# Cross attention with feed-forward: maxima seven steps ahead, small units regrouped, sixteen batches written out

**Profile.** One profiled execution on the slowest core, in us unless ns is written; L12 is line 12 of the kernel. 1 busy time (PEld: TensorE's weight loads), 2 busy tenths in 40 slices (PEclk: granted clock), 3 DMA queues, 4 the chain that ended last, 5 costly groups with the idle time before them and its releaser, 6 DMA issues. The chain is left out here.

```text
span 1312.5 us, 24885 instructions
## 1 busy us (share of the span) xinstructions
PE 1196.2 (91%) x6656; PEld 630.8 (48%) x6656; DVE 945.9 (72%) x1876; ACT 853.8 (65%) x1578; POOL 559.4 (43%) x546
## 2 busy tenths in 40 slices
PE   2789989999999989999999999989997986999998
PEld 1544444444444434444444444444443334788887
DVE  5369787777788777878787878787877635566664
ACT  2237767676767666767676767767675565576764
POOL 5063454546373736373746455454621123122221
PEclk9999999899999899999989999999999587999999
DMA  3254464545354453545453544464446201222221
GB/s 112 48 98 99 100 150 104 140 103 142 96 134 118 111 130 100 144 109 133 104 131 98 131 112 120 113 141 113 119 102 177 62 33 59 97 77 83 91 69 65
DMA packets 69974, 140.04 MB, mean 107 GB/s; under 512 B 16625, under 2 KB 20209, under 8 KB 67825
## 3 DMA queue, kind: packets, MB, share of 16 engines
q1 hardware_dynamic: 64576, 136.88, 39.9%
q10 hardware_dynamic: 5296, 2.11, 0.6%
HBM read 45.10 MB, written 34.08 MB: 60 GB/s over the span
## 5 line engine op out<-in xcount | busy, mean ns | idle before, releaser
L772 DVE TENSOR_REDUCE neg_max<-m_ps 128x1 f32<-128x512 f32 x1024 | 652.9, 682 | 186.5 <-PE m_ps L1004 164.3
L576 ACT ACTIVATE probs<-e_ps 128x512 f32<-128x512 f32 x1024 | 563.6, 604 | 261.9 <-PE e_ps L1015 224.9
L1004 PE MATMUL m_ps<-stacks 48*128 48x512 f32 x1024 | 405.2, 472 | 18.8 <-DVE neg_max L772 17.4
L1015 PE MATMUL e_ps<-stacks 50*128 50x512 f32 x1024 | 390.2, 461 | 28.6 <-DMA stacks<-m_parts 23.2
L1015 PEld LDWEIGHTS e_ps<-stacks 50*128 50x128 f32 x1024 | 163.9, 192 | 278.9 <-ACT probs L576 160.8
L1024 PE MATMUL pv_ps<-probs,v_ones 128*32 128x512 f32 x2048 | 286.6, 633 | 5.0 <-ACT probs L576 4.5
L1004 PEld LDWEIGHTS m_ps<-stacks 48*128 48x128 f32 x1024 | 167.0, 192 | 51.5 <-DVE neg_max L772 48.7
L443 POOL TENSOR_SCALAR rstd_k<-mv_k 128x4 f32<-128x4 f32 x16 | 3.7, 230 | 304.7 <-DVE mv_k L735 304.7
L652 ACT ACTIVATE stacks<-e_ps,b_col 128x512 fp32r<-128x512 f32 x64 | 44.3, 692 | 62.3 <-PE e_ps L1092 62.0
L1024 PEld LDWEIGHTS pv_ps<-probs,v_ones 128*32 128x32 f32 x2048 | 41.1, 110 | 87.8 <-issue 43.7
L475 POOL TENSOR_TENSOR parts<-full_kq,parts 128x512 fp32r<-128x512 f32 x60 | 77.1, 1285 | 9.1 <-POOL parts L473 0.5
(11 more groups left out here) (110 smaller groups left out, 1589.8 us busy)
## 6 DMA issues: line engine op xcount, KB each, us to landing
stacks<-parts SPq DMA_DIRECT2D x384, 128.0 KB, 3.8
ctx_scratch<-pv_sb SPq DMA_DIRECT2D x64, 256.0 KB, 3.4
kv_in<-in_ctx_dram SPq DMA_DIRECT2D x16, 512.0 KB, 6.5
x_in<-in_x_dram SPq DMA_DIRECT2D x16, 512.0 KB, 4.0
q_res<-ln_q SPq DMA_DIRECT2D x16, 512.0 KB, 4.6
ctx_raw<-ctx_scratch SPq DMA_DIRECT2D x32, 256.0 KB
inv_sum<-inv_scratch SPq DMA_DIRECT2D x32, 256.0 KB
r_scratch<-r_out SPq DMA_DIRECT2D x16, 512.0 KB, 4.0
```

What stands on the lines that cost most here:

```text
L576: act.activation(probs[:, s % 2, j, :], e_ps[ER.bank(("e", s, k))][:, :], ACT.Exp, scale=SCALE).then_inc(e_taken, 1)
L772: dve.tensor_reduce(neg_max[:, g % 2, col:col + 1], m_ps[MR.bank(unit)][:, :], AX_X, ALU.max, negate=True).then_inc(m_taken, 1)
L1004: pe.matmul(m_ps[MR.bank(unit)][:, :], q_rows[:, c * P:(c + 1) * P], k_rows, start=True, stop=True).then_inc(m_made, 1)
L1015: pe.matmul(e_ps[ER.bank(unit)][:, :], k_rows[:, c * P:(c + 1) * P], q_rows, start=True, stop=True).then_inc(e_made, 1)
```

**Timings so far.**

| what | value |
|---|---|
| time, median of 3 runs | 1305.18 us (1302.08 to 1315.98) |
| profiled execution: time, span | 1314.33 us, 1312.5 us |
| TensorE (PE) busy | 1196.2 us, 91% |
| VectorE (DVE) busy | 945.9 us, 72% |
| ScalarE (ACT) busy | 853.8 us, 65% |
| GpSimd (POOL) busy | 559.4 us, 43% |
| granted TensorE clock, mean | 0.965 |
| first addition of the position table (DVE), which the first transpose needs | from 7.71 us, 1.23 us long |
| score tiles L1015 | 1024, from 90.9 to 1078.7 us |

**Reference program.**

```python
q  = transpose(zt_prev + pos_enc);  kv = transpose(za + pos_enc)
q  = layer_norm(q, ln_q_g, ln_q_b); kv = layer_norm(kv, ln_kv_g, ln_kv_b)
Q, K, V = split(q @ Wq), split(kv @ Wk), split(kv @ Wv)
ctx = softmax(Q @ K^T / sqrt(16)) @ V        # per head, 512 x 512
r   = ctx @ Wo + q
h   = layer_norm(r, ffn_ln_g, ffn_ln_b)
out = transpose(gelu(h @ W1 + b1) @ W2 + b2 + r)
```

**Change tried.**

- Row maxima are made KC + 3 = 7 steps ahead in place of 6. Their transpose and split come at the end of a group's second step, in place of the middle of the third, and the transfer of the maxima in the third step in place of the fourth.
- The small units of preparation are regrouped: both halves of an input transpose in one step (1 for k, 3 for q), values at steps 2, 4, 5, 6, normalised tiles at 9 and 10, projections at 13 to 15, output projection at 11 and 12. VectorE's statistics and normalisation move with them.
- In the start, the input transposes no longer wait for the memset of ones in v_ones, and the split of the weights moves into the first batch's steps (ScalarE at step 4, VectorE at step 8). The layer norm vectors are loaded by SyncE.
- The first feed-forward tile is transposed in and out and evicted during the last attention batch. The last batch's context is scaled and projected one turn later in the feed-forward (B_INV, B_WO).
- All batches are written out on every engine; there is no attention loop left. The feed-forward loop stays, over turns 4 to 13 in place of 2 to 13.

The core of the diff:

```diff
 B_FIRST, B_LOOP, B_TAIL = -2, 2, 12
+B_INV, B_WO = 1, 2
...
-    LEAD = KC + 2
+    LEAD = KC + 3
...
+    IN_AT = {1: "k", 3: "q"}
+    V_AT = {2: 0, 4: 1, 5: 2, 6: 3}
+    OUT_AT = {9: "k", 10: "q"}
+    WO_AT = {11: 0, 12: 1}
+    P_AT = {13: ("k", 0), 14: ("k", 1), 15: ("q", 0)}
...
         e_places += [(("e", s, k), 0) for k in range(HG)]
-        m_places += [(("m", s, k), q_off) for k in range(2)]
-        if s % KC == 2:
-            m_places.append((("mt", s), int(s + 2 >= STEPS)))
-        m_places += [(("m", s, k), q_off) for k in (2, 3)]
+        m_places += [(("m", s, k), q_off) for k in range(HG)]
+        if s % KC == 1:
+            m_places.append((("mt", s), int(s + 3 >= STEPS)))
         if s == 0:
             e_places.append((("p", "q", 1), 1))
-        if 1 <= s <= 4:
-            e_places.append((("v", s - 1), 1))
-        if 4 <= s <= 7:
-            e_places.append((("in", "kkqq"[s - 4], s % 2), 2))
-        if s in (9, 12):
-            e_places += [(("out", "kq"[s // 12], t), 2) for t in range(CT)]
-        if s in (10, 11):
-            m_places.append((("wo", s - 10), -1))
-        if s >= 13:
-            e_places.append((("p", "kkq"[s - 13], (s - 13) % 2), 2))
+        if s in IN_AT:
+            e_places += [(("in", IN_AT[s], half), 2) for half in range(2)]
+        if s in V_AT:
+            e_places.append((("v", V_AT[s]), 1))
+        if s in OUT_AT:
+            e_places += [(("out", OUT_AT[s], t), 2) for t in range(CT)]
+        if s in WO_AT:
+            m_places.append((("wo", WO_AT[s]), -1))
+        if s in P_AT:
+            e_places.append((("p",) + P_AT[s], 2))
...
         def batches(eng, batch):
-            for b in range(B_FIRST, B_LOOP):
+            for b in range(B_FIRST, B):
                 batch(b, b % 2)
-            with eng.Fori(B_LOOP // 2, B_TAIL // 2) as i:
-                batch(2 * i, 0)
-                batch(2 * i + 1, 1)
-            for b in range(B_TAIL, B):
-                batch(b, b % 2)
 
         def turns(eng, turn):
-            turn(0, 0)
-            turn(1, 1)
-            with eng.Fori(1, B // 2 - 1) as i:
+            for b in range(B_WO + 2):
+                turn(b, b % 2)
+            with eng.Fori(B_WO // 2 + 1, B // 2 - 1) as i:
                 turn(2 * i, 0)
                 turn(2 * i + 1, 1)
...
                 def batch(b, par):
+                    if whole(b) and b == -1:
+                        for g in range(NG - 1):
+                            fill_stack(0, g, 0)
                     if on(b):
                         fill_stack(b, NG - 1, par)
                     if on(b - 1):
                         store_pv(b - 1, NG - 1)
                         load_ctx(b - 1)
-                        store_inverse(b - 1)
-                    if on(b + 1):
-                        fill_stack(b + 1, 0, 1 - par)
-                    if on(b):
-                        store_pv(b, 0)
-                    if on(b - 1):
-                        spread_inverse(b - 1)
                     if on(b + 3):
                         load(b + 3, "k")
                         load(b + 3, "q")
-                    if on(b + 1):
+                    if on(b - 1):
+                        store_inverse(b - 1)
+                    if on(b + 1) and not zero(b + 1):
+                        fill_stack(b + 1, 0, 1 - par)
+                    if on(b - 1):
+                        spread_inverse(b - 1)
+                    if on(b):
+                        store_pv(b, 0)
+                    if on(b + 1) and not zero(b + 1):
                         fill_stack(b + 1, 1, 1 - par)
                     if on(b):
                         store_pv(b, 1)
-                    if on(b + 1):
+                    if on(b + 1) and not zero(b + 1):
                         fill_stack(b + 1, 2, 1 - par)
                     if on(b - 1):
                         store_r(b - 1)
...
                 batches(sp, batch)
+                store_pv(B - 1, NG - 1)
                 load_r(2, 0)
-                store_pv(B - 1, NG - 1)
                 load_ctx(B - 1)
+                load_r(3, 1)
                 store_inverse(B - 1)
                 spread_inverse(B - 1)
+                store(0)
+                load_r(4, 0)
+                store(1)
+                load_r(5, 1)
+                store(2)
+                sp.wait_ge(r_stored, (B - 1) * DMA)
                 store_r(B - 1)
-                load_r(3, 1)
-                store(0)
-                with sp.Fori(1, B // 2 - 1) as i:
+                sp.wait_ge(r_stored, B * DMA)
+                with sp.Fori(2, B // 2 - 1) as i:
...
                     for s in range(STEPS):
                         if on(b):
                             exp(b, s, 0)
-                        if s % KC == 3:
+                        if on(b):
+                            exp(b, s, 1)
+                        if s % KC == 2:
                             place_max(b, s - 1)
                         if on(b):
-                            exp(b, s, 1)
                             exp(b, s, 2)
                         if s % KC == 0:
...
+                        if s in IN_AT and on(b + 2):
+                            take_tok(b, IN_AT[s], 0)
+                            take_tok(b, IN_AT[s], 1)
+                        if s == 4 and zero(b + 2):
+                            split_weights()
+                            act.wait_ge(vectors, 7 * DMA)
+                        if s in V_AT and on(b + 1):
+                            take_v(b, V_AT[s], 1 - par)
+                        if s in OUT_AT and on(b + 2):
+                            for t in range(CT):
+                                take_ln(b, OUT_AT[s], par, t)
+                        if s in P_AT and on(b + 2):
+                            take_proj(b, *P_AT[s])
+                        if is_last(b) and s == 12:
                             take_tok_f(0, 0)
                             take_tok_f(0, 1)
+                        if is_last(b) and s == 15:
+                            take_ln_f(0)
...
-                for dst, v in ((gq, ln_q_g), (bq, ln_q_b), (gk, ln_kv_g), (bk, ln_kv_b),
-                               (gf, ffn_g), (bf, ffn_b), (b2_col, b2)):
-                    act.dma_start(dst, v.rearrange("(t p) -> p t", p=P),
-                                  allow_slow_non_contiguous=True).then_inc(weights, DMA)
-                act.wait_ge(weights, 11 * DMA)
-                for n in "kqvo":
-                    for k in range(CT):
-                        to, of = w_split[n][:, 0, k, :], w_raw[n][:, k, :]
-                        if n in "kq":
-                            to = to.rearrange("p (t d u) -> p t d u", t=CT, d=D)
-                            of = of.rearrange("p (t u d) -> p t d u", t=CT, d=D)
-                        act.activation(to, of, ACT.Copy).then_inc(w_hi_done, 1)
+                act.wait_ge(consts, 2)
+                act.activation(rstd["q"][:, :], neg_half[:, :], ACT.Copy)
                 batches(act, batch)
                 take_pv(B - 1, NG - 1)
                 act.wait_ge(ffw_weights, 3 * DMA)
-                take_ln_f(0)
                 turns(act, turn)
...
                     prep, first = on(b + 2), zero(b + 2)
                     for s in range(STEPS):
                         row_max(b, s, 0)
+                        if prep and s in (2, 4):
+                            token_stats(b + 2, "kq"[s // 4], 0)
+                        if prep and s in (7, 8):
+                            normalise(b + 2, "q", 2 * s - 14)
                         row_max(b, s, 1)
-                        if s % KC == 2:
-                            split_max(b, s)
+                        if prep and s in (7, 8):
+                            normalise(b + 2, "q", 2 * s - 13)
                         if s in (0, 1) and zero(b + 1):
                             split_proj("q", s)
-                        if prep and s in (5, 7):
-                            token_stats(b + 2, "kq"[s // 7], 0)
-                        if prep and s in (6, 8):
-                            token_stats(b + 2, "kq"[s // 8], 1)
-                        if prep and s == 11:
-                            normalise(b + 2, "q")
                         row_max(b, s, 2)
+                        if prep and s in (2, 4):
+                            token_stats(b + 2, "kq"[s // 4], 1)
+                        if prep and s in (3, 5):
+                            mean_var(b + 2, "kq"[s // 5])
                         row_max(b, s, 3)
-                        if prep and s in (6, 8):
-                            mean_var(b + 2, "kq"[s // 8])
-                        if prep and s == 7 and early(b + 2):
-                            normalise(b + 2, "k")
+                        if s % KC == 1:
+                            split_max(b, s)
+                        if prep and s == 6 and early(b + 2):
+                            for c in range(KC):
```

(125 more changed lines are left out.)

33 lines of the change are left out of this document (10 added, 23 removed).

**Forecast.** The prediction took TensorE to bound the kernel where the change acts, busy for 61.67 of 65 us in attention. Its terms, 17 + 8 + 6 + 5 + 26 = 62 us, gave 1243 us, from 1205 to 1290.

**Effect.** Change in run time: -7.0%.

The changed kernel takes 1217.3 us as a median of four runs (1209.33 to 1221.4) against 1310.58 us before (1302.08 to 1327.1). The ratio is 0.9301, 95% interval 0.9214 to 0.9388: 7% faster, 93 us by the medians. Three executions (1327.1 us here and 1327.35 and 1403.56 us among the experiments) ran in a slower state of the chip; the ratios leave them out and the medians do not, and without the first the median before is 1305.18 us and the gain 88 us. The profiled execution took 1217.54 us, its span is 1215.8 us, the mean granted clock 0.980 against 0.965.

The account below looks back on a forecast made before the run.

Parts of the forecast that it names:

- only idle time and half clock could be won: Attention: TensorE's work stays the same; only its idle time and half-clock stretches can be won.
- a danger: Batches: paired transposes and evictions delay exponentials, VectorE's maxima come later; 1325 us; chance of slower by over 1% 0.10.
- Waits for the maxima's transfer: Middle of attention: starting the row maxima's transfer about 3 us earlier wins 17 us of TensorE's 23.2 us waits.
- Half clock within the batches: Near the middle of a batch: some falls to half clock go with the short waits before them, 8 us.
- Loop edges: Once per attention loop turn TensorE idles 1.1 us; writing the batches out takes away five such edges, 6 us.
- straight code free: Attention batches written out: fetching longer straight code should cost nothing visible.
- The start: Kernel start: 2 us from the first transpose's unneeded memset wait, 3 from moving the weight split; 5 us.
- The 2 us for the memset: Start: first transpose waited 10.6 us for an unneeded memset; its input is ready at 8.9 us, so 2 us.
- The end: From 985 to 1140 us: earlier feed-forward transpose and later last output projection win back half the idle and clock loss, 26 us.

**Why the prediction was right, and where its sum was not.**

The forecast was 1243 us, between 1205 and 1290, faster by 62 us; the measurement is 1217.3 us, faster by 93. The direction and the reasoning that only idle time and half clock could be won hold: the matmuls of batches 0 to 13 are the same 4912, and the batch fell from 62.9 to 58.4 us. The sum of the terms held too little, and one term was missing.

**The main cause: the regrouping of the small units.** With the places of the transposes, values, normalisations and projections put back, together with the order of transfers and of GpSimd's work that belongs to them, the changed kernel took 1262.07 us in place of 1217.3, and a batch of the former loop 61.1 us in place of 58.4. That is 45 us, about half of the 93: 9 in the start and 37 in batches 0 to 13, less about 2 in batches 14 and 15. The prediction held the regrouping only as a danger: that paired input transposes and two evictions in a step would hold up the exponentials and end at 1325 us. That step failed, though what it feared is in the trace: the two steps with the pairs became longer (3.25 to 3.52 us and 3.24 to 4.24 us), and TensorE waits 4.5 us for the evictions of the second pair, against 0.8 with the regrouping put back. Four other steps of the batch became 5.3 us shorter together, which the prediction did not look at.

Of the 37 us in batches 0 to 13, 13.7 are idle time of TensorE (41.1 us with the regrouping put back, 27.4 without). The largest part is the output projection, which waited 11.4 us for GpSimd's split of the context in its old place, and not at all one step later with GpSimd's new order (in the kernel before, with its loop, this wait was 6.9 us in these batches); 6.2 us are waits for the maxima's transfer, and the waits for evictions and for VectorE's maxima rose by 3.7 and 2.3. Another 12 us are the clock (30.7 us at half clock against 6.8). The last 11 us are in recorded busy time, and which unit carries them is open.

VectorE's four normalisations of q in one block, which the change spreads, are a small part of this: over batches 0 to 13 of the kernel before, TensorE stopped eight times behind them, 5.8 us in all. The block is costly in another place. With the four normalisations in one block in step 8, and the output projection one step earlier, the changed kernel took 1276.6 us: there the block runs beside GpSimd's split of the context, takes 4.04 us in the batch looked at, and leaves TensorE idle for 3.73 us and at a granted clock of 0.63 in the 8 us that follow.

**Waits for the maxima's transfer, forecast 17 us.** They fell from 23.2 to 10.4 us, 12.8. With the maxima alone put back (six steps ahead, transposed and sent at their old places), they are 17.5 us, so the earlier maxima account for 7 us of it; with the regrouping alone put back they are 15.7 us, so the regrouping accounts for about 5. With the maxima put back the kernel took 1226.61 us, 9 us more by the medians (the intervals overlap), and that came mostly from the last two batches: 116.2 us in place of 107.7, with one wait of 4.48 us and 23.9 us at half clock. The earlier batches stayed at 58.7 us, and the start was 3.5 us shorter. The mechanism was right, the term oversized, and its value lay mostly at the end. The sum also held one wait twice: the 4.96 us of the last batch before stand in these 23.2 us and in the idle time from which the end was worked out.

**Half clock within the batches, forecast 8 us.** Batches 0 to 13 spent 34.0 us at half clock before and 6.8 us after: 13.6 us won. The direction was right, the size too small. With the regrouping put back 30.7 us at half clock return, with the maxima put back 10.2, so here too it is mostly the regrouping that acts, and not the shorter waits for the transfer from which the term was argued. These are single executions.

**Loop edges, forecast 6 us; straight code free.** The kernel before with nothing but its loop written out took 1293.79 us in place of 1306.8, 13 us by the medians and 17.5 us by the ratio of 0.9866; the changed kernel with the loop back took 1237.35 us, 20 us more. The term was sized by 1.1 us of idle TensorE an edge. VectorE, which it did not price, stands for 2.49 and 2.32 us at one edge and for 19.1 us in eight such waits, and with the loop written out these waits are gone; that late maxima carry the rest of the loss into the batch behind the edge is likely and not shown. That longer straight code costs nothing visible is right: in both kernels with a loop the written-out batches are the shorter ones (61.1 against 62.9 us, 58.0 against 60.7).

**The start, forecast 5 us.** It gave 22.5 us (91.5 to 69.0). The 2 us for the memset were right (1.5 us, since the first transpose waits for its input now), the rest was far too small: with the old places of the units the first exponential comes at 78.4 us, so 13 us lie in the moved weight split, stack transfers and first waits together, and 9 us in the regrouping, which acts on the preparation too. These 13 us were not taken apart by a run. Of the gain 14 us are idle time of TensorE (39.1 to 25.1), and it came although 23.9 us of the new start are at half clock, against none before.

**The end, forecast 26 us.** The forecast added 26.5 us of idle TensorE and 29.6 us lost to the clock and said half, which is 28. Batches 14 and 15 and the rest gave 12.8 and 6.0 us, 18.8 together. In batches 14 and 15 idle time did not fall at all (12.8 and 12.6 us); the gain is the clock, 0.83 to 0.98 (37 us less at half clock, worth 18 us), and about 6 us of that are lost again in recorded busy time. Of these 12.8 us, 8.5 are the maxima's. Three stretches at half clock, 17.0 us, are left in the passage to the feed-forward, where TensorE waits for normalised tiles (9.5 us in three waits).

Taken together, by medians and by the profiled executions: units 45 us, loop 13 to 20, maxima 9, the start without the units 13, the end without the maxima and the loop about 6 (with the loop back, batches 14 and 15 took 111.8 us in place of 107.7). That is 86 to 93 us, against 93 measured; the parts were mostly undone one at a time and act on one another, so the sum is a check and not a proof.

**What to carry to other kernels.**

Ask for a unit only after its input is made: one output projection a batch, asked for a step too early, cost TensorE 11.4 us of waits over 14 written-out batches. When an engine feeds few banks of a bottleneck engine, look at how long its other work can hold it up and at what runs beside it: four normalisations in one block stopped TensorE for at most 0.80 us in their old place, and for 2.7 to 3.8 us beside GpSimd's split of the context, where the kernel took 1276.6 us in place of 1217.3. Move the order of the DMA queue together with the units it waits for, since with one half without the other the kernel took 1384.25 us. Look at each step of a batch and not at its mean, and price a loop's edge on every engine, not only on the busiest.

**What the runs showed of the hardware.**

**The recorded busy time of TensorE is not its work.** The same 4912 matmuls of batches 0 to 13 are recorded as 37.0 us less busy after the change; the clock explains 13.6, and so about 23 us of the gain stood in no idle column. The lengths of single matmuls say little of it: the median record of the tiles for the exponentials fell from 492 to 398 ns, but that of the tiles for the maxima stayed (493 and 492), because both kinds are recorded as either about 0.40 or about 0.50 us. Starts say more. From a transpose of maxima to the start of the next matmul it takes 0.21 us in the kernel before and 0.07 after, 11.6 against 4.2 us for the 56 of them, with no idle time recorded; with the maxima put back to the middle of their step it is 11.6 us again. The other 16 us were not traced.

**VectorE's normalisation lasts 0.40 to 1.52 us for the same 128 x 256 elements.** From 400 to 900 us, the kernel with the block in step 8 has a median of 695 ns, the changed kernel 406 and the kernel before, with its block in step 11, 404. A block with no GpSimd operation beside it takes 1.37 us, four times 0.40 or 0.41; the long ones run beside GpSimd's tensor operations, as one of 1.39 us beside a subtraction of 1.28. The Trainium skill, "SBUF — State Buffer", section Terms, says that VectorE and GpSimd share a port pair that one of them holds for a whole instruction while the other "fully blocks". The trace agrees: the block of 4.04 us in step 8 lies beside GpSimd's two casts and two subtractions and ends within 0.2 us of the last of them; no run here takes GpSimd away, so the port as the cause is not shown.

**At a loop's edge VectorE stands, waiting for nothing that the profile shows.** In the kernel before it stood for 2.3 to 2.5 us twice at an edge, eight times and 19.1 us in all; in the changed kernel with its loop four times, 22.1 us in all and up to 5.7 us. Written out, these waits are gone. Where the time goes stays open.

**A stop can be paid again in clock.** Three stops of TensorE were read together with the stretch at half clock behind them: 4.96 us for a transfer in the last batch of the kernel before (30.7 us at half clock, so 15.3 us lost), 4.48 us with the old maxima (23.9 us, 12 lost), 3.73 us behind the block (6.8 us, 3.4 lost). In the last batches a stop cost about three times itself on top of itself. Not every stop does: the kernel before waited 10.6 and 7.8 us in its start at a granted clock of 1.00 throughout, and its written-out form, with the same start, spent 34 us of it at half clock, so this differs from one execution to the next.
